# A graph-attention layer on one core: one tile of each turn loaded row by row by SyncE, thirteen early groups, the strays counted during the projection

**Trace summary.** One profiled execution on the slowest core, in us unless ns is written; L12 is line 12 of the kernel. 1 busy time (PEld: TensorE's weight loads), 2 busy tenths in 40 slices (PEclk: granted clock), 3 DMA queues, 4 the chain that ended last, 5 costly groups with the idle time before them and its releaser, 6 DMA issues.

```text
span 2143.9 us, 48252 instructions
## 1 busy us (share of the span) xinstructions
PE 1799.0 (84%) x12797; PEld 1638.6 (76%) x12797; DVE 1645.9 (77%) x3734; ACT 819.0 (38%) x1901; POOL 1595.9 (74%) x1686
## 2 busy tenths in 40 slices
PE   7899888888788888788888788988778887888887
PEld 6788777877777878677887778877778777778786
DVE  4689989977787777787777777777777777877777
ACT  2454444443333333333333333333333333433326
POOL 6777777777777777777777777777777777777765
PEclk9987789766676676776666676666766767766658
DMA  9866766766666666666666666666666566666664
GB/s 347 293 210 217 241 216 219 239 194 207 208 201 198 215 204 194 213 203 194 211 207 194 206 217 195 197 217 201 188 217 208 183 217 213 193 202 207 201 240 120
DMA packets 193450, 452.82 MB, mean 211 GB/s; under 512 B 92846, under 2 KB 101886, under 8 KB 179200
## 3 DMA queue, kind: packets, MB, share of 16 engines
q0 software_dynamic: 78384, 213.10, 32.2%
q10 hardware_dynamic: 86776, 173.69, 24.4%
q1 hardware_dynamic: 27992, 63.45, 8.8%
HBM read 420.10 MB, written 29.98 MB: 210 GB/s over the span
## 4 chain that ended last, share of the span: by engine, by line
POOL 53%; issue 20%; PE 10%; DVE 9%; DMA 4%; DVEq 1%; SPq 1%; ACT 1%; ACTq 0%; POOLq 0%
POOL ring L581 53%; DMA ring<-kv_rows,src_t 3%; PE agg_ps L947 3%; PE eh_ps L941 2%; DVE kq L1290 2%; DVE ssum L1293 2%; DVE kq L1285 2%; PE agg_ps L949 1%; DVE ring L1136 1%; DVEq L1215 1%; PE qe_ps L931 1%; DMA q_rows<-q_st 1%; DMA acc<-in_xT 1%; PE qe_ps L836 1%; PE eh_ps L836 0%
## 5 line engine op out<-in xcount | busy, mean ns | idle before, releaser
L581 POOL DMA_INDIRECT ring<-kv_rows,src_t x1601 | 1513.7, 945 | 491.7 <-issue 480.3
L941 PE MATMUL eh_ps<-we_sb,ea 128*128 128x128 f32 x3322 | 680.4, 369 | 158.9 <-DVE kq L1290 154.7
L941 PEld LDWEIGHTS eh_ps<-we_sb,ea 128*128 128x128 f32 x3322 | 585.6, 265 | 206.4 <-DVE kq L1290 163.5
L947 PE MATMUL agg_ps<-onehot,ring 128*128 128x42 f32 x3322 | 592.5, 343 | 0.0
L947 PEld LDWEIGHTS agg_ps<-onehot,ring 128*128 128x128 f32 x3322 | 570.0, 258 | 0.0
L1285 DVE TENSOR_TENSOR kq<-ring,qe_ps 128x512 f32<-128x512 f32 x416 | 284.4, 684 | 343.2 <-DMA ring<-kv_rows,src_t 273.8
L665 ACT ACTIVATE qe_ps<-sclip 128x32 f32<-128x32 f32 x416 | 83.6, 201 | 1203.5 <-DVE sclip L1295 1107.4
L931 PE MATMUL qe_ps<-q_win,ohT 126*128 126x128 bf16 x1661 | 214.5, 269 | 151.6 <-DVE ring L1136 143.5
L931 PEld LDWEIGHTS qe_ps<-q_win,ohT 126*128 126x128 bf16 x1661 | 145.1, 121 | 216.4 <-issue 191.8
L659 ACT ACTIVATE ohT<-ohT,ones 126x512 bf16<-126x512 bf16 x416 | 300.2, 722 | 13.5
L1290 DVE TENSOR_TENSOR kq<-kq,eh_ps 128x512 f32<-128x512 f32 x416 | 285.5, 686 | 23.1 <-DVE kq L1285 5.2
(11 more groups left out here) (165 smaller groups left out, 841.9 us busy)
## 6 DMA issues: line engine op xcount, KB each, us to landing
ea<-in_edgeT ACTq DMA_DIRECT2D x102, 1024.0 KB
rel_wide<-rel_rows ACTq DMA_DIRECT2D x102, 512.0 KB
ring<-kv_rows,src_t POOLq DMA_INDIRECT x1601
row_kv<-kv_rows SPq DMA_DIRECT2D x1536, 1.0 KB
q_win<-q_rows ACTq DMA_DIRECT2D x410, 31.5 KB
kv_rows<-ring SPq DMA_DIRECT2D x24, 512.0 KB, 6.2
q_rows<-q_st SPq DMA_DIRECT2D x27, 360.0 KB
ring<-in_xT SPq DMA_DIRECT2D x12, 512.0 KB, 11.6
```

Of the source, the lines that this page charges most:

```text
L581: pool.indirect_dma_start(out=kv[:, s, j, :], out_offset=None, in_=kv_rows, in_offset=bass.IndirectOffsetOnAxis(ap=src_t[:, n * TILES + j: ...
L941: pe.matmul(eh_ps[s % 2][:, j * P:(j + 1) * P], ea[:, s % EARS, j * P:(j + 1) * P], we_sb[:, :], start=True, stop=True)
L947: pe.matmul(msg_ps[s % 2], kv[:, room_of(s), j, D:KV], onehot[:, s % 8, j, :], start=(j == 0), stop=(j == tiles_of(n) - 1))
```

**Timings so far.**

| what | before |
|---|---|
| time, median of 3 runs | 2145.89 us (2144.7 to 2147.45) |
| the profiled execution's own time | 2145.83 us |
| its span in the profile | 2143.9 us |
| GpSimd (POOL) busy | 1595.9 us, 74% |
| its gathers from the table (L581) | x1601, 945 ns each, idle before them 491.7 us, 480.3 of it issue |
| TensorE (PE) busy, mean granted clock | 1799.0 us, 84%; 0.719 |
| VectorE (DVE) busy | 1645.9 us, 77% |
| VectorE idle ahead of L1285, waiting for the gathers | 273.8 us |
| chain that ended last | POOL 53%, issue 20%, PE 10%, DVE 9%, DMA 4% |
| rows loaded by SyncE | x1536, 1 KB each |

**Reference program.**

```python
Q = (x @ WQ).reshape(N, H, dh); K = (x @ WK).reshape(N, H, dh); V = (x @ WV).reshape(N, H, dh)
Eh = (edge_attr @ WE).reshape(-1, H, dh)
src, dst = edge_index
score = K[src] * Q[dst] / sqrt(dh) * Eh
score = exp(clip(score.sum(-1, keepdims=True), -5, 5))
msg = V[src] * score
wV = segment_sum(msg, dst, N);  Z = segment_sum(score, dst, N)
h = x + (wV / (Z + 1e-6)).reshape(N, D)
h = (h - h.mean(0)) * rsqrt(var(h, 0) + 1e-5) * gamma + beta
out = layernorm(x + h)
```

**Change tried.** SyncE loads the last tile of group 14 in every turn from the second on, in four quarters of 32 rows, sixteen numbers by one load; the store of the next block of Q stands before the last quarter. Thirteen groups are gathered early instead of twelve, with another pace, and GpSimd waits for the table only after the count of strays. The count is summed at chunk 20 and turned into a number at chunk 21 of the projection. The large load of `src_t` and that of `row_src` go behind the first loads of the edge loop, two clearings move from GpSimd to VectorE, and the third block of Q is prepared five chunks later.

```diff
-HEAD = 1
-LIFT = 12
+HEAD = 0
+LIFT = 13
-RAWS = 2
-Q_STORES = {4: 0, 5: 1, 14: 2}
+RAWS = 3
+Q_STORES = {4: 0, 5: 1, 20: 2}
-PACE = (2, 3, 5, 7, 8, 10, 12, 15, 17, 19)
+PACE = (1, 2, 3, 5, 6, 8, 10, 12, 14, 16, 18)
-ROW_STEP = 4
+ROW_STEP = 16
...
-        in_ps = agg_ps[0][0:1, 320:321]
+        in_ps = aux_ps[0:1, 0:1]
...
-            return n % SLOTS == ROW_GROUP and n // SLOTS % 2 == 0 and 2 <= n // SLOTS < TURNS - 1
+            return n % SLOTS == ROW_GROUP and n >= SLOTS
...
-            sp.dma_start(src_t[:, soon:NT], src[:, soon:NT]).then_inc(idx_landed[2], 16)
-            sp.dma_start(row_src[:, :], src_rows).then_inc(rows_named, 16)
...
-            def load_rows(t, half):
-                sp.wait_ge(row_free[half], t - half)
-                for k in range(half * P // ROW_STEP // 2, (half + 1) * P // ROW_STEP // 2):
-                    _, rows = nc.values_load_multi_w_load_instructions(row_src[k:k + 1, ds((t - half) * 2 - 2, ROW_STEP)], engines=[sp.engine], min_val=0, max_val=N - 1,
+            def load_rows(t, quarter):
+                if quarter % 2 == 0:
+                    sp.wait_ge(row_free[quarter // 2], t)
+                steps = P // 4 // ROW_STEP
+                for k in range(quarter * steps, (quarter + 1) * steps):
+                    _, rows = nc.values_load_multi_w_load_instructions(row_src[k:k + 1, ds((t - 1) * ROW_STEP, ROW_STEP)], engines=[sp.engine], min_val=0, max_val=N - 1,
...
-                        sp.dma_start(row_kv[p:p + 1, :], kv_rows[ds(row, 1), :]).then_inc(row_landed[half], 16)
-
-            def turn_loads(t, half=None, last=False):
+                        sp.dma_start(row_kv[p:p + 1, :], kv_rows[ds(row, 1), :]).then_inc(row_landed[quarter], 16)
+
+            def turn_loads(t, last=False):
...
-                if half is not None:
-                    load_rows(t, half)
+                for quarter in range(3):
+                    load_rows(t, quarter)
                 if not last:
                     sp.wait_ge(q_lo, t + 3)
                     sp.dma_start(q_block(t * BLK + 2 * BLK), ...).then_inc(q_stored, 16)
+                load_rows(t, 3)
...
+            sp.dma_start(src_t[:, soon:NT], src[:, soon:NT]).then_inc(idx_landed[2], 16)
+            sp.dma_start(row_src[:, :], src_rows).then_inc(rows_named, 16)
...
-            with sp.Fori(1, TURNS - 2, 2) as t:
-                turn_loads(t, 0)
-                turn_loads(t + 1, 1)
-            turn_loads(TURNS - 1, last=True)
+            with sp.Fori(1, TURNS - 1) as t:
+                turn_loads(t)
+            turn_loads(TURNS - 1, True)
...
-            for s in range(KVB):
-                pool.wait_ge(kv_stored[s], stores_into(s))
+            def table_stored():
+                for s in range(KVB):
+                    pool.wait_ge(kv_stored[s], stores_into(s))
...
-            for n in range(LIFT, LIFT + HEAD):
-                gather(n)
-            strays(pool, lambda: None, stray_gathers, strays_over)
-            for n in range(LIFT + HEAD, NG):
+            strays(pool, table_stored, stray_gathers, strays_over)
+            table_stored()
+            for n in range(LIFT, NG):
                 gather(n)
...
             def keep_rows(t, half):
-                act.wait_ge(row_landed[half], 16 * HALF // 4 * t)
+                for quarter in (2 * half, 2 * half + 1):
+                    act.wait_ge(row_landed[quarter], 16 * P // 4 * t)
...
-                    if kept and u in (6, 12):
+                    if turn != 0 and u in (6, 12):
                         keep_rows(t, u // 12)
...
+                if c == 20:
+                    pe.wait_ge(inside_done, 1)
+                    pe.wait_ge(q_rem, 3)
+                    pe.matmul(in_ps, ones[:, :], inside[:, :], start=True, stop=True).then_inc(inside_sum, 1)
...
-            pe.wait_ge(inside_done, 1)
-            pe.wait_ge(q_rem, 3)
-            pe.matmul(in_ps, ones[:, :], inside[:, :], start=True, stop=True).then_inc(inside_sum, 1)
...
+                if c == 21:
+                    dve.wait_ge(inside_sum, 1)
+                    nc.vector.tensor_scalar(stray_i[:, :], in_ps, -1.0, float(E), ALU.mult, ALU.add).then_inc(stray_known, 1)
+                if c == 18:
+                    nc.vector.memset(zero_sb[:, :], 0.0).then_inc(z_moved, 1)
+                    nc.vector.memset(z_live[0:HEADS, :], 0.0).then_inc(z_moved, 1)
...
-                        by_pool = (TILES - 1) * (t + 1) + (t + 3) // 2 if s == ROW_GROUP else TILES * go + tiles_of(n)
+                        by_pool = (TILES - 1) * t + TILES if s == ROW_GROUP else TILES * go + tiles_of(n)
```

More of the change, by code:

```diff
@@ L67, in build @@
     assert D == P and SLOTS % EARS == 0 and EARS % QUAD == 0 and NG % SLOTS == 0 and ROWS <= P and NT == src.shape[1] and LASTB <= NB and (N - (CHUNKS - 1) * NB) % TILES == 0
-    assert REACH + WIN <= 2 * BLK and NX == (TURNS + 1) * BLK and 0 < PIECES - LIFT < ROOM0 - 1 and LASTB % TILES == 0
+    assert REACH + WIN <= 2 * BLK and NX == (TURNS + 1) * BLK and 0 <= PIECES - LIFT < ROOM0 - 1 and LASTB % TILES == 0
     with ExitStack() as ctx:
@@ L110, in build @@
         first_t = sb("first_t", [P, NG], I32)
-        row_src = sb("row_src", [P // ROW_STEP, ROW_STEP * (TURNS // 2 - 1)], I32)
+        row_src = sb("row_src", [P // ROW_STEP, ROW_STEP * (TURNS - 1)], I32)
         row_kv = sb("row_kv", [P, KV])
@@ L118, in build @@
         minus_w = sb("minus_w", [P, 1])
+        zero_sb = sb("zero_sb", [HEADS, 1])
         sel0 = sb("sel0", [2 * HEADS, HEADS])
@@ L181, in build @@
         x_low = ring[:, ROOM0 * PIECE:SLOTS * PIECE]
-        x_high = ring[:, 0:(PIECES - LIFT) * PIECE]
+        x_high = ring[:, 0:max(PIECES - LIFT, 1) * PIECE]
         y_one = ea[:, 0:4, :]
@@ L223, in build @@
         rows_named = sem("rows_named")
-        row_landed = [sem(f"row_landed{k}") for k in range(2)]
+        row_landed = [sem(f"row_landed{k}") for k in range(4)]
         row_free = [sem(f"row_free{k}") for k in range(2)]
@@ L252, in build @@
         z_moved = sem("z_moved")
+        zero_made = sem("zero_made")
         zr_done = sem("zr_done")
@@ L525, in _ @@
             nc.gpsimd.memset(ident[:, :], 0.0).then_inc(ident_zero, 1)
-            nc.gpsimd.memset(zeros, 0.0).then_inc(zeros_made, 1)
             pool.wait_ge(ident_zero, 1)
@@ L565, in _ @@
                 lift(g, kv_landed[room_of(g)])
-            pool.wait_ge(rel_made, 1)
-            nc.gpsimd.memset(z_live[0:HEADS, :], 0.0).then_inc(z_moved, 1)
-            for s in range(KVB):
-                pool.wait_ge(kv_stored[s], stores_into(s))
+            def table_stored():
+                for s in range(KVB):
+                    pool.wait_ge(kv_stored[s], stores_into(s))
             def gather(n):
@@ L633, in _ @@
                     middle(1, 1, kq, QP)
-                if c == 9:
+                if c == 14:
                     act.wait_ge(q_stored, 32)
                     highest(2, 0, aux_ps, QP)
-                if c == 11:
+                if c == 16:
                     middle(2, 0, q_rest, QP)
@@ L698, in late_keep @@
                 act.wait_ge(proj_ready, 2 * (CHUNKS + g) + 1)
+                if room_of(g) < KVB:
+                    act.wait_ge(kv_stored[room_of(g)], stores_into(room_of(g)))
                 rows = kv[:, room_of(g), 0:2, :].rearrange("p j d -> p (j d)")
@@ L726, in keep_rows, with edge_turn @@
                 room, lo = room_of(ROW_GROUP), half * HALF // 2
-                act.wait_ge(row_landed[half], 16 * HALF // 4 * t)
+                for quarter in (2 * half, 2 * half + 1):
+                    act.wait_ge(row_landed[quarter], 16 * P // 4 * t)
                 act.wait_ge(agg_ready, (t - 1) * SLOTS + ROW_GROUP + 1)
-                nc.scalar.copy(kv[lo:lo + HALF // 2, room, TILES - 1, :], row_kv[lo:lo + HALF // 2, :]).then_inc(row_free[half], 2)
-            def edge_turn(t, kept=False):
+                nc.scalar.copy(kv[lo:lo + HALF // 2, room, TILES - 1, :], row_kv[lo:lo + HALF // 2, :]).then_inc(row_free[half], 1)
+            def edge_turn(t):
                 turn = t if isinstance(t, int) else None
@@ L771, in _ @@
                 act.sem_inc(row_free[half], 1)
-            with act.Fori(1, TURNS - 2, 2) as t:
+            with act.Fori(1, TURNS - 1) as t:
                 edge_turn(t)
-                edge_turn(t + 1, True)
             edge_turn(TURNS - 1)
@@ L1026, in _ @@
             QP = BLK // TILES
+            nc.vector.memset(zeros, 0.0).then_inc(zeros_made, 1)
             nc.vector.memset(ones[:, :], 1.0)
@@ L1079, in _ @@
                     lowest(1, 1, kq, QP)
-                if c == 10:
+                if c == 15:
                     remainder(2, 0, aux_ps, q_rest, QP)
-                if c == 12:
+                if c == 17:
                     lowest(2, 0, q_rest, QP)
@@ L1120, in _ @@
                                                    op0=ALU.is_lt, op1=ALU.mult, accum_out=inside[:, :]).then_inc(inside_done, 1)
+                if c == 21:
```

(28 more changed lines are left out.)

**Predicted.** GpSimd's gathers were taken to bound the kernel: 17 fewer at 1.250 us give 21.3 us less, with 1 us each allowed back for ring room and late rows. Forecast 2,126 us, 2,121 to 2,134.

**Effect.** Faster: a run takes 0.83% less time than it did.

The changed kernel takes 2129.93 us (2127.75 to 2130.76) beside 2146.67 us for the kernel before: a ratio of 0.9917, 95% interval 0.9905 to 0.993, or 16.7 us less. A second comparison on another occasion gave 2129.46 beside 2147.45 us, a ratio of 0.9913 (0.9899 to 0.9926), 18.0 us less. The forecast was 2,126 us, 19.9 us less than the 2145.89 us measured before it.

A forecast was written before the change was run, and what follows sets the result against it.

The forecast's parts named there:

- GpSimd's unbroken stream of table gathers: From the projection's end to the last group: 1,601 gathers at 1.250 us bound the kernel; 17 fewer give 21.3 us less.
- the earlier count: Before the first group: strays known some microseconds earlier should let that group begin earlier.
- The step that was too large: GpSimd's stream: each gather removed comes off the end one for one if the start is no later and nothing holds it.
- The hold on the ring: From group 16 on, a gather needs its room freed; group 16 asks at 93 us, first sums end near 95.6; 1 us.
- The start: GpSimd's first gather of the stream: expected within a microsecond of 78 us.
- The early gathers: In the projection: four more gathers, 5.0 us, cost nothing if the early ones still end before the table is stored.
- Late rows: Turn 1: rows asked for only at its start come some microseconds late; the ring takes most up, 1 us allowed.
- The way to a slower kernel: SP's row loads: at 0.65 us a row, 128 rows need 83 us and SP sets the turn; about 2,300 us.

**Why the prediction was right in kind and 2 to 3 us too large in size.**

**The main cause.** GpSimd's unbroken stream of table gathers bounds the kernel, and the change makes it shorter: 1,601 gathers became 1,584 at an unchanged 1.25 us each, worth 21.3 us. The last gather ended 19.1 us earlier in the profiled execution (2060.73 us against 2079.82), and the kernel became 16.7 us faster in one comparison and 18.0 us in another. Done alone, loading one tile of each of 25 turns by rows took 10.3 us off; the rest of the change alone, with the rows put back, took 3.0 us off. With the strays counted late again the kernel was 18.2 us below the kernel before, not to be told apart from the whole change, so the earlier count is no source of the gain that these times resolve.

**The step that was too large** was that whatever takes gathers out of the stream comes off the end one for one, 17 times 1.25 us. Nothing in the traces speaks against it for 24 of the 25 tiles, but it fails for that of the last turn. With that one tile given back to GpSimd the stream was a gather longer and the kernel took 2126.03 us, 20.4 us below the kernel before, where its 16 gathers fewer than before are worth 20.0; the interval of this time overlaps that of the whole change, so the size rests on the traces. Two things are behind it. First, in the changed kernel the end is set by the landing of group 413, the third from the end, whose gathers come before those of group 414: a gather taken out of group 414 leaves 413 where it was, so 1.25 us of the sum is worth nothing. Second, SyncE's 128 rows of the last turn take 62.4 us and stand in front of its twelve loads of x. These then go out within 15.2 us at the last gathers, and group 413 was started 5.6 us behind its last gather where it was 4.4 before. Holding the loads of x back in the same way, with no rows in the last turn, brought the 5.6 us back. In the five traces with these loads close together it is 5.6 to 5.7 us, in the three with them spread 4.4 to 4.6; in the last 4 us of the gathers the mean share of the DMA engines stood at 0.98 to 1.07 in the five and at 0.81 to 0.93 in the three. Together that is 2.4 us between the last gather and the last group (7.0 against 4.6). The Trainium skill's page DMA: Bandwidth & Descriptors says in its section on queues, rings and completion order that a DMA engine takes turns between the queues that have work for it; the later landing beside a bunch from another queue agrees with that.

**How much was lost behind the last gather, in all**: 64.1, 64.6 and 64.7 us lay there in the three traces without rows in the last turn and the loads of x spread, 66.6 to 68.7 us in the four with such rows, and 63.0 us in the one with the loads held back and no rows. Between the profiles shown of the two kernels the growth is 4.1 us: 2.4 us up to the start of the last group, which are the two things above, 1.2 us from there to the statistics of the batch, and 0.5 us after these. The middle part follows TensorE's granted clock: 13.7 us in the four traces where it was 0.50 throughout, 12.2 to 12.6 us in the three where it rose to 1.00 for a part (a mean of 0.64), and 9.4 us at a mean of 0.86 in the one with the loads held back. So the time of that last kernel, 17.9 us below the kernel before, does not show its late landing. Two of the four at 0.50 had no rows in the last turn, so this part is not the rows'. The forecast had nothing for any of this.

**The hold on the ring was foreseen and mis-sized.** It was put at 1 us, at group 16. It came at group 26, which wants the room of group 10 around 146 us, and was 0 to 3.1 us beyond the usual in six traces with thirteen early groups. The kernel before had 0.5 us of it in the same place, though the prediction saw no wait in its stream. With the rows put back it took 2.6 us more than before, of the 5.0 us that the thirteenth early group saves. It was long where TensorE's granted clock had fallen to 0.50 or 0.55 ahead of those sums, and short where it stood at 1.00.

**The start was right on the whole.** It was put within a microsecond of 78 us. The profiled execution had 79.88, which cost it 1.8 us, but a second profile of the same kernel had 78.03, and three other kernels with this projection 77.5 to 78.9. The early gathers ended at 72.2 us, before the table had landed, as forecast.

**Late rows cost the stream nothing**, where 1 us was allowed. ScalarE waited 64.1 us for them in ten places and the ring took it up. The way to a slower kernel, a row at 0.65 us, went the other way: 0.487 us with sixteen numbers by one load, 0.57 with four. The load itself shows why: it took 0.47 us for four numbers and 1.14 us for sixteen, 0.118 and 0.071 us a row, so it grows with the numbers, but less than they do; that is about half of what a row became cheaper by. The same page of the Trainium skill, under latency and other measured facts, gives a `tensor_load` a floor of about 0.6 us, which the compiler unrolls by four to spread. The loads of four numbers, TENSOR_LOAD in the trace, lie below that with their 0.47 us, and the measurement decides.

**What to carry to other kernels.**

Where one engine issues without a gap from start to end, count its instructions and price them: that gave the sign and most of the size. But ask for each instruction that is taken away what is released behind it: in the last turn the end hung on an earlier group's landing, and the helper that took the work over was also the one that had to prepare the tail. Try giving such work back in the last turn (20.4 us below the kernel before here, against 16.7 and 18.0, with intervals that overlap), and look at what a helper's queue holds behind a long run of small DMAs.

**What the runs showed of the hardware.**

- The first gather of one and the same projection lay between 77.5 and 79.9 us in five traces: a shift of 2 us at the start of one profile says nothing of a change.
- In the first turn TensorE's granted clock fell to 0.50 between 140 and 142 us in one execution and stayed at 1.00 in another, after the same idle time of 1.8 us before the same matmuls; their first eight products took 2.05 and 1.13 us. Through the ring the other engine's stream was held 2.6 us in the one and 0.7 us in the other.
- A share of 20% of SP's queue in the chain that ended last went with a stream of gathers on another engine that never waited for it.
- One load into SyncE's registers took 0.47 us (median of 384) with four numbers and 1.14 us (median of 200) with sixteen.
